# Transformer layer on one core: the work that prepares a chunk is reordered within its eight slots

## The diff under test

- `v_tok` becomes a buffer of its own instead of an alias of `xn`; the normalisation no longer waits for the store of the values.
- The two `remainder` passes of a chunk move from between the second and third maxima of slots 0 and 1 to behind the shift row of slots 1 and 3; `round_high` moves from slots 0 and 1 to 0 and 2. `write_image` follows in slots 2 and 4, `read_keys` and `load_v` in slot 4, `read_queries` in slot 5.
- The four normalisations of a chunk, all at the end of slot 3, become one in each of slots 0, 1, 2 and 4; the statistics and the power ahead of them move to slots 5 to 7 of the chunk before.
- The normalisation of the second layer norm, the copy of its rows and one small exponential move from the end of the slot to between the exponentials.
- In the setup the second chunk's normalisation is issued before the rounding of the first, and the second chunk's path follows the order of all the others. The ones rows of `k_diag` are written with four times as many repeats of a row a quarter as long.

The diff, cut to its core (left out: the size of `ones_k`, which becomes a quarter, and, in every stream, `soon` without `and not first` and `farther = live(T + 3, CHUNKS)`):

```diff
@@ -156,7 +156,7 @@
...
         low = sb("low", [P, 2, GA, R, C], F32R)
-        v_tok = xn
+        v_tok = sb("v_tok", [P, NT, E])
 
...
@@ -396,6 +396,13 @@
...
 
+        def mark_ones(eng, par):
+            eng.wait_ge(s_diag[par], 1)
+            for h in range(HG):
+                row = SLOT * h + SHIFT
+                eng.dma_start(k_diag[row:row + 1, par, h, :, :].bitcast(F32).rearrange("p g (a i) -> p (g a) i", a=4),
+                              ones_k[h:h + 1, :].bitcast(F32).unsqueeze(1).broadcast_to([1, 4 * CG, S // 4])).then_inc(s_ones[par], 16)
+
         def rows_of(ap, i, n=1):
...
@@ -464,6 +471,7 @@
...
                 apart(sp, s_img[0], 16 * PARTS * (u + 1))
+                apart(sp, s_diag[u % 2], 1)
                 apart(sp, s_s2, CG * HG * (u - 1))
...
@@ -479,21 +487,21 @@
...
             write_flat(0, 1)
+            store_v(0)
             read_compact(0, 0)
...
             write_image(0, 1)
-            sp.wait_ge(s_diag[0], 1)
             read_keys(0, 0)
...
             read_queries(0, 0)
-            store_v(0)
+            for n in range(2):
+                write_flat(1, n)
+            load_x_at(2, 0)
+            for n in range(2):
+                read_compact(1, n)
             sp.wait_ge(s_pool0, POOL_VSLOT)
             load_v(0, 0)
-            write_flat(1, 0)
-            write_flat(1, 1)
-            read_compact(1, 0)
-            read_compact(1, 1)
             sp.wait_ge(s_dve0, DVE_ROWS)
...
@@ -514,37 +522,33 @@
...
                 ahead = live(T + 2, CHUNKS)
-                soon = live(T + 1, CHUNKS) and live(T, CHUNKS) and not first
-                if ahead and s == 0:
-                    load_x_at(T + 2, par)
+                soon = live(T + 1, CHUNKS) and live(T, CHUNKS)
+                farther = live(T + 3, CHUNKS)
                 if isinstance(it, int) and it == 0 and 6 <= g < 6 + NE:
                     late_load(g - 6)
+                if first and s == 0:
+                    store_v(1)
                 if first and s == 1:
-                    store_v(1)
-                    write_image(1, 0)
-                    write_image(1, 1)
-                if first and s == 2:
-                    sp.wait_ge(s_diag[1], 1)
-                    read_keys(1, 1)
-                if first and s == 3:
-                    load_v(1, 1)
-                    read_queries(1, 1)
+                    mark_ones(sp, 1)
+                if soon and not first and s == 0:
+                    read_compact(T + 1, 1)
+                if soon and s == 2:
+                    write_image(T + 1, 0)
+                if soon and s == 4:
+                    write_image(T + 1, 1)
+                    read_keys(T + 1, 1 - par)
+                    load_v(T + 1, 1 - par)
+                if soon and s == 5:
+                    read_queries(T + 1, 1 - par)
                 if ahead and s == 5:
                     store_v(T + 2)
+                if farther and s == 4:
+                    load_x_at(T + 3, 1 - par)
                 if ahead and s == 6:
...
                     read_compact(T + 2, 0)
-                if soon and s == 0:
-                    read_compact(T + 1, 1)
-                if soon and s in (1, 2):
-                    write_image(T + 1, s - 1)
-                if soon and s == 3:
-                    read_keys(T + 1, 1 - par)
-                if soon and s == 4:
-                    read_queries(T + 1, 1 - par)
-                    load_v(T + 1, 1 - par)
                 if g % GB == 2 and live(GB * it + g // GB - 2, NB):
...
@@ -646,6 +650,7 @@
...
             pool.memset(q_pack[:, 1, :, :].bitcast(F32).rearrange("p g i -> p (g i)"), 0.0).then_inc(s_pool0, 1)
+            layer_power(1)
             pool.memset(neg[:, :, :], 0.0).then_inc(s_pool0, 1)
...
@@ -662,7 +667,6 @@
...
                                pattern=[[1, P]], channel_multiplier=-1).then_inc(s_pool0, 1)
-            layer_power(1)
             pool.iota(expert_idi[:, :], pattern=[[1, NE]], base=0, channel_multiplier=0).then_inc(s_pool0, 1)
...
@@ -701,8 +706,10 @@
...
                     pool.wait_ge(s_pad, 16 * NE)
-                if ahead and s == 2:
-                    layer_power(T + 2)
+                if first and s == 1:
+                    layer_power(2)
+                if farther and s == 7:
+                    layer_power(T + 3)
                 if g % GB == 2 and live(GB * it + g // GB - 2, NB):
...
@@ -832,6 +839,7 @@
...
                 dve.wait_ge(s_pV, u + 1)
+                after(dve, s_vst, 16 * u)
                 dve.tensor_tensor(v_tok[:, :, :], bank[:, :].rearrange("p (a e) -> p a e", a=NT),
...
@@ -950,10 +958,8 @@
...
             layer_mean(1)
-            for n in range(2):
-                remainder(0, n)
+            layer_offset(1)
             values(0, pS2[0])
-            layer_offset(1)
 
...
@@ -970,7 +976,8 @@
...
             assert dve0[0] == DVE_LATE
-            values(1, pS2[0])
+            for n in range(2):
+                remainder(0, n)
             dve.wait_ge(s_pool0, POOL_SETUP)
...
@@ -999,16 +1007,12 @@
...
                     gates(B - 4, b)
-                if ahead and s == 2:
-                    layer_mean(T + 2)
-                if ahead and s == 3:
+                if j == 3 and live(B - 2, NB):
+                    batch_offset(B - 2)
+                if ahead and not first and s == 0:
                     layer_offset(T + 2)
...
                     maxima(1)
-                if first and s in (0, 1):
-                    remainder(1, s)
-                if soon and s in (0, 1):
-                    remainder(T + 1, s)
                 if j == 0 and live(B - 1, NB):
...
@@ -1023,8 +1027,6 @@
...
                     mark_chosen(B - 3)
-                if j == 3 and live(B - 2, NB):
-                    batch_offset(B - 2)
                 if j == 3 and live(B - 3, NB):
...
@@ -1043,12 +1045,22 @@
...
                                              op0=ALU.mult, op1=ALU.min).then_inc(s_nm, 1)
+                if first and s == 0:
+                    values(1, pS2[0])
+                    layer_stats(2, 0, 1)
+                    layer_mean(2)
+                if first and s == 1:
+                    layer_offset(2)
+                if soon and s in (1, 3):
+                    remainder(T + 1, s // 2)
                 if ahead and s == 4:
                     values(T + 2, pP[1])
+                if farther and s == 5:
+                    layer_stats(T + 3, 1 - par, (T + 3) // 2)
+                if farther and s == 6:
+                    layer_mean(T + 3)
                 if j == 1 and live(B - 2, NB):
                     batch_mean(B - 2)
-                if ahead and s == 1:
-                    layer_stats(T + 2, par, it + 1)
 
...
@@ -1179,41 +1191,34 @@
...
 
-            def normalise(t, par):
+            def normalise(t, par, tiles):
                 act.wait_ge(s_off, t + 1)
                 after(act, s_pA, 2 * (t - 1) + 1)
-                after(act, s_vst, 16 * t)
-                for a in range(NT):
+                for a in tiles:
                     act.activation(xn[:, a, :], x_in[:, par, a, :], ACT.Identity, scale=rstd[:, a:a + 1],
...
 
-            def mark_ones(par):
-                act.wait_ge(s_diag[par], 1)
-                for h in range(HG):
-                    row = SLOT * h + SHIFT
-                    act.dma_start(k_diag[row:row + 1, par, h, :, :].bitcast(F32),
-                                  ones_k[h:h + 1, :].bitcast(F32).unsqueeze(1).broadcast_to([1, CG, S])).then_inc(s_ones[par], 16)
-
-            normalise(0, 0)
+            act.wait_ge(s_one, 1)
+            mark_ones(act, 0)
+            normalise(0, 0, range(NT))
             act.wait_ge(s_dve0, DVE_COLUMNS)
...
                 flatten(0, n)
-            act.wait_ge(s_one, 1)
-            mark_ones(0)
+            normalise(1, 1, range(NT))
+            modulate(1)
+            flatten(1, 0)
             for n in range(2):
                 round_high(0, n)
-            normalise(1, 1)
-            modulate(1)
-            for n in range(2):
-                flatten(1, n)
+            flatten(1, 1)
 
...
                 ahead = live(T + 2, CHUNKS)
-                soon = live(T + 1, CHUNKS) and live(T, CHUNKS) and not first
+                soon = live(T + 1, CHUNKS) and live(T, CHUNKS)
+                farther = live(T + 3, CHUNKS)
                 B, j = GB * it + g // GB, g % GB
...
@@ -1242,18 +1247,29 @@
...
                     act.copy(h2T[:, :], pO[:, S:2 * S]).then_inc(s_h2c, 1)
+                if ahead and s == 4:
+                    normalise(T + 2, par, [3])
                 if live(G - 2, GROUPS):
                     exponentials(1)
+                if j == 3 and live(B - 2, NB):
+
+                    act.wait_ge(s_off2, B - 1)
+                    after(act, s_h2, B - 2)
+                    for k in range(NBLK):
```

(39 more changed lines are left out.)

## The program it belongs to

```python
h = _layernorm(x) * (1 + ca) + sa                 # x: (32, 256, 128)
q = (h @ Wq.T + bq).reshape(b, H, s, D)           # H = 16 heads, D = 8; k and v alike
# the reshape is made on the flat (s, e) block, so a head is 16 consecutive tokens
scores = jnp.where(mask, qk, 0.0) * D ** -0.5     # band of +-128 positions
x = x + ga * (softmax(scores) @ v)
h = _layernorm(x) * (1 + cb) + sb
x = x + gb * moe(h)                               # 8 experts, top 2, hidden 512, gelu
```

## Where the time went without the edit

| | before |
|---|---|
| time, median of 3 runs | 1226.85 us (1225.69 to 1231.61) |
| profiled execution, its own time | 1226.16 us |
| its span | 1224.0 us |
| TensorE busy | 84% |
| VectorE busy | 60% |
| ScalarE busy | 57% |
| GpSimd busy | 58% |
| mean granted TensorE clock | 0.922 of full speed |

### Profiler output for the unedited kernel

The page is one execution under the profiler, slowest core; times in us unless marked ns, Lnnn a source line. Parts: engine busy times, 40 slices in busy tenths (PEclk is TensorE's granted clock), DMA queues, the critical chain, the costliest instruction groups (busy, mean ns, idle before and its releaser), DMA issues.

```text
span 1224.0 us, 26435 instructions
## 1 busy us (share of the span) xinstructions
PE 1026.1 (84%) x7939; PEld 808.1 (66%) x7939; DVE 728.6 (60%) x2383; ACT 693.1 (57%) x1715; POOL 704.7 (58%) x991
## 2 busy tenths in 40 slices
PE   3288969889789888898988988897189999999967
PEld 1166657667667666676666766774178888888842
DVE  2266566767667666676676766674445555555525
ACT  2156656667666676675666766575145555555520
POOL 9024457657666676676666766687625555555530
PEclk8689979989989899997998999998589999999989
DMA  3678875656647667566565564611162222222238
GB/s 87 141 172 236 144 154 121 132 140 116 136 126 128 152 116 135 136 124 142 118 132 146 110 136 122 102 37 42 44 210 80 69 69 69 69 69 65 61 119 319
DMA packets 334330, 147.71 MB, mean 121 GB/s; under 512 B 212330, under 2 KB 297972, under 8 KB 334228
## 3 DMA queue, kind: packets, MB, share of 16 engines
q1 hardware_dynamic: 323092, 124.21, 45.2%
q0 software_dynamic: 8704, 17.97, 4.8%
q10 hardware_dynamic: 2432, 4.26, 0.9%
HBM read 81.06 MB, written 65.26 MB: 120 GB/s over the span
## 4 chain that ended last, share of the span: by engine, by line
POOL 37%; issue 33%; DMA 15%; PE 7%; DVE 3%; SPq 3%; POOLq 1%; ACT 1%; DVEq 0%; ACTq 0%
POOL x_expert L717 9%; DMA y_token<-y_out,dest 7%; DMA x_expert<-h_rows,row_i 6%; POOL probs L699 5%; POOL probs L697 5%; POOL y_token L779 3%; POOL h_rows L743 2%; POOL h2f L762 2%; POOL x_res L766 2%; DMA fin_y<-y_token 2%; POOL rstd L634 2%; PE pO L1559 2%; POOL h2f L757 1%; POOL rstd L627 1%; SPq L436 1%
## 5 line engine op out<-in xcount | busy, mean ns | idle before, releaser
L779 POOL DMA_INDIRECT y_token<-y_out,dest x144 | 152.2, 1057 | 146.1 <-DVE row_gate L1121 62.5
L697 POOL TENSOR_SCALAR_AFFINE_SELECT probs<-probs 128x512 f32<-128x512 f32 x128 | 86.5, 676 | 257.2 <-ACT probs L1228 256.7
L985 DVE TENSOR_REDUCE row_max<-pS1b 128x2 f32<-128x512 f32 x256 | 173.9, 679 | 62.0 <-PE pS1b L1394 59.8
L985 DVE TENSOR_REDUCE row_max<-pS1a 128x2 f32<-128x512 f32 x256 | 175.3, 685 | 59.6 <-PE pS1a L1394 58.9
L1391 PE MATMUL pS1a<-k_diag,q_pack 128*128 128x256 f32 x512 | 136.2, 349 | 58.8 <-DVE row_max L985 58.8
L1228 ACT ACTIVATE probs<-pS2b 128x512 f32<-128x512 f32 x256 | 154.6, 604 | 45.2 <-PE pS2b L1406 43.5
L1228 ACT ACTIVATE probs<-pS2a 128x512 f32<-128x512 f32 x256 | 153.8, 601 | 6.3 <-PE pS2a L1406 4.6
L1391 PEld LDWEIGHTS pS1a<-k_diag,q_pack 128*128 128x128 f32 x512 | 83.8, 203 | 106.4 <-DVE row_max L985 82.8
L717 POOL DMA_INDIRECT x_expert<-h_rows,row_i x128 | 130.6, 1020 | 35.2 <-issue 35.2
L1559 PEld LDWEIGHTS pO<-w_ring,hidT 128*128 128x128 f32 x1152 | 137.9, 193 | 17.9 <-issue 16.0
L1559 PE MATMUL pO<-w_ring,hidT 128*128 128x128 f32 x1152 | 143.8, 278 | 4.1 <-DVE y_sum L1137 3.4
(11 more groups left out here) (219 smaller groups left out, 2223.6 us busy)
## 6 DMA issues: line engine op xcount, KB each, us to landing
images<-high SPq DMA_DIRECT2D x64, 256.0 KB, 2.4
k_diag<-images SPq DMA_DIRECT2D x64, 192.0 KB
q_pack<-images SPq DMA_DIRECT2D x64, 192.0 KB
xs<-x_expert SPq DMA_DIRECT2D x72, 130.0 KB, 2.3
flats<-flat SPq DMA_DIRECT2D x32, 256.0 KB, 2.4
compact<-flats SPq DMA_DIRECT2D x128, 64.0 KB, 3.2
images<-low SPq DMA_DIRECT2D x32, 256.0 KB, 2.6
fin_y<-y_token SPq DMA_DIRECT2D x16, 512.0 KB, 6.0
```

What stands on the lines that cost most here:

```text
L697: pool.affine_select(out=pr[:, :, P:2 * P], in_=pr[:, :, P:2 * P], compare_op=ALU.is_ge, fill=0.0, base=0, pattern=[[0, HG], [-1, P]], cha ...
L779: pool.indirect_dma_start(y_token[:, :], bass.IndirectOffsetOnAxis(ap=dest[:, (u - 1) % SU, k:k + 1], axis=0), y_out[:, (u - 1) % 2, k, :] ...
L985: dve.tensor_reduce(row_max[:, g % 2, h, :], pS1[h % 2][:, :].rearrange("p (k j) -> p k j", k=NBLK), AX_X, ALU.max).then_inc(s_red, 1)
```

## A guess before measuring

TensorE was taken to bound the attention slots, broken by waits for a chunk's preparation. 4.4 us a chunk over 14 chunks gives 62 us, the setup 5: 1226.85 - 62 - 5 = 1160 us, 8 times in 10 between 1138 and 1188.

## Measured

New time over old: 0.966, so faster.

The changed kernel takes 1186.62 us, median of 4 runs (1181.68 to 1187.71), against 1227.96 us before in the same comparison (1225.69 to 1231.61). The ratio is 0.966, 95% interval 0.964 to 0.969: faster by 41.3 us. The profiled execution took a span of 1183.6 us, 40.4 us less than the 1224.0 us before.

What follows compares the result with a forecast made beforehand.

Steps and rivals of the forecast that it cites:

- Remainders between the maxima: Slots 0 and 1: TensorE's waits for row maxima behind VectorE's remainder would go, 3.9 us a chunk won.
- Norms spread over slots: Attention slots: of TensorE's 1.4 us a chunk wait for shifted queries behind four bunched normalisations, 0.5 us would be won.
- What the change gives back: Slots that now carry a normalisation or remainder: the rest of the 1.4 us queries wait, 0.9 us a chunk, returns there.
- The prediction's case against itself: Chunk starts: keys and queries, read a slot later, land after slot 7; 5 us for each of 14 chunks, 1230 us.
- The setup: Before the first slot: first scores 10 us earlier with the values' own buffer, 5 us taken back by second chunk's later transfers.
- The expert steps: The expert steps were to stay as they are.

## Review

### Why the prediction was right in the direction and mis-sized in its terms

**The main cause.** In the kernel before, VectorE's remainder of the next chunk stood between the second and third row maxima of slots 0 and 1, and TensorE waited behind it for the maxima, 42.6 us in 550 us. Moving the remainders behind the shift row, with the roundings and transfers that go with them, is the gain: done alone in the kernel before it took the time from 1224.4 to 1154.9 us, 70 us. The whole change won only 41 us, because it also put the load of the input rows of the chunk three ahead into slot 4, last behind the slow transfers of keys and values, and their reader on VectorE one slot later. VectorE stood 53.1 us in 13 waits for these rows, one in each of the first thirteen chunks, in front of the maxima of slot 6. With nothing but that load moved to slot 1 the changed kernel took 1141.4 us, so the late load cost 45 us (42.6 us between the profiled executions).

**Remainders between the maxima, counted at 3.9 us a chunk: the wait was right, the clock had no term.** With the remainders moved alone a chunk shortened from 50.2 to 45.0 us, 5.2 a chunk, and slots 0 and 1 together went from 16.4 to 11.0 us. These are the third to the fourteenth chunk in the kernel before and in that one (length, then busy time of TensorE, its weight loads, VectorE, ScalarE and GpSimd, then the granted clock, DMA share, GB/s):

```profile
146.69:749.44 602.75, 524.87 (x4496) 404.82 (x4488) 407.88 (x1297) 399.05 (x961) 395.45 (x600) 0.93 0.61 132
142.40:682.90 540.50, 498.39 (x4496) 377.72 (x4488) 411.06 (x1296) 399.40 (x961) 391.75 (x600) 1.00 0.67 146
```

TensorE's idle time fell from 77.9 to 42.1 us, 3.0 us a chunk. The waits that the prediction counted fell from 46.0 to 4.5 us, 3.5 us a chunk, and other idle time grew by 0.5. The remaining 2.2 us a chunk are busy time: the same 4496 matmuls took 524.9 us at a mean granted clock of 0.93 and 498.4 us at 1.00. The waits went together with a lower clock, for which the prediction had no term. In the kernel before the granted clock stood at 0.50 behind a wait in slot 1 (411 to 413 us) and a pair of score matmuls took 0.74 us there against 0.50 at full clock, while with the remainders moved alone the same slots were at 1.00 throughout (376 to 384 us). The 42.6 us also held one wait of 8.4 us in the third chunk that is no sample of the others; the other 21 make 34.3 us, 3.1 us a chunk. In the eleven chunks behind the third one a chunk shortened by 5.1 us.

**Norms spread over slots, 0.5 us a chunk net: about right, by a sum of larger parts.** Slot 4 went from 7.2 to 5.9 us and the wait for the shifted queries, 15.8 us with the norms bunched, vanished. Against that the layer norm's offset, now in slot 0, waits for GpSimd's power, as this timeline of the changed kernel shows, and the second maximum of the slot with it, 15.3 us in 12 waits; from the fourth chunk to the fourteenth slot 0 takes 6.3 us, against 4.6 with the remainders moved alone:

```profile
436.38 0.40 DVE L832 SCALAR_TENSOR_TENSOR mean_off<-mean_var,rstd 128x4 f32<-128x4 f32 x1 [1.27 <-POOL rstd L631]
436.70 0.68 DVE L993 TENSOR_REDUCE row_max<-pS1b 128x2 f32<-128x512 f32 x1
```

With the load in slot 1, a chunk took 44.5 us, against 45.0 with the remainders moved alone: 0.5 us for everything else that the change does inside a chunk, and 0.8 us in the eleven chunks behind the third.

**What the change gives back, 0.9 us a chunk, in the slots that now carry a normalisation or a remainder: the step that failed.** Here the prediction looked only at instructions that had moved, and not at the transfers they read. What came back was 4.3 us a chunk in slots 6 and 7, which carry neither, through a wait on a transfer. Both halves were in the diff: the load went from the start of slot 0 to the end of slot 4, and the statistics that read it from slot 1 to slot 5. The distance to the reader stayed about one slot; what changed is what stands ahead in the queue. In the kernel before the load was issued in 0.62 us and nothing waited for it. The prediction's case against itself was that transfers land late, which is the right kind, but it named the keys and queries, which are read a slot later. In the two kernels without the late load these cost nothing in slots 5 to 7, which took 6.13, 5.14 and 4.6 us as before. So 62 us were counted for fourteen chunks, and between the end of the second and the end of the sixteenth the changed kernel gained 41.5 us (44.1 - 2.6). With the load in slot 1 it was 73.9 us (85.7 - 11.8). Two errors of opposite sign, the clock's share left out and the late load not seen, left the time, 1186.6 us, just inside the range of 1138 to 1188; that it lies there is luck.

**The setup, 10 us earlier and 5 us kept: first half right, second half not in this kernel.** The first scores came at 44.62 instead of 54.65 us, when the first queries landed. By the end of the second chunk 2.6 us of the lead were left. With the load of the rows in slot 1 it was 11.8 us, so most of the loss was the same late load: slots 6 and 7 of the first chunk took 7.4 and 6.0 us instead of 3.8 and 4.8, and slot 6 of the second chunk 12.6 us instead of 5.1. And the buffer alone, put into the kernel before, won nothing (ratio 0.999, 0.998 to 1.001): the wait passed from the normalisation to the rounded keys, whose transfers stood in the queue behind the values. So the lead of the changed kernel needs the new order; whether the order alone would give it was not tried.

**The expert steps, unchanged: nearly.** From the last shift row to the end of the span it was 387.3 us before and 391.0 us after, 3.7 us more. What these 3.7 us are stays open; with the load in slot 1 it was 390.0 us, with the remainders moved alone 387.1, and with the values' buffer alone 389.6.

### What to carry to other kernels

Work for a later stage belongs behind the last instruction of a slot that anybody waits for, but a wait on a transfer delays everything behind it there too: VectorE's wait at the end of slot 5 held up all maxima of slot 6. When a reader is moved, look at where its transfer stands in the issuing queue, what stands ahead of it, and how long that holds the queue; here a load of 0.62 us took 3.36 us to be issued, and the late rows cost 45 us over thirteen chunks. A wait on the bounding engine can cost more than its length, as its clock falls with it: read busy time and granted clock of the same matmuls before and after. When a wait keeps its name in the profile but its count changes, place it by slot before calling it the old one.

### What the hardware showed that was not expected

- In these traces the time that a transfer takes to be issued changed with what stood ahead. In the eighth chunk the same 256 KB load took 0.62 us to be issued and 3.2 us to land in slot 1, and 3.36 and 6.0 us behind the values, whose two transfers of pieces of 8 numbers took 6.29 us to be issued. Moved away, it left its place to the queries' four, 4.56 us instead of 1.67. The Trainium skill, "DMA: Bandwidth & Descriptors", section "Queues, rings and completion order", says that on each DMA engine descriptors are consumed in ring order; the longer time to landing behind the values agrees with that. Why the issue itself takes longer was not isolated.
- A wait of 3.5 us on VectorE lengthened two slots, by 3.2 and 1.1 us in the mean. From 422 us on the granted clock was 0.62 in 2 us and then 0.50 for 4 us. In slot 7 of the fifth and eleventh chunks the mean granted clock was 1.00 and the slot took 4.5 us, about as in the kernel before; in the other nine of the third to thirteenth it was 0.75 to 0.96 and the slot took 5.4 to 6.8 us. So what the wait cost in the slot behind it went with the clock.
